# Source rows gathered after the first table, destination numbers over the direct edges' rows, memberships and words moved

### What does this kernel compute?

```python
h = relu(layernorm(x))
feat = concatenate([h[src], h[dst]], axis=1)          # 8192 x 2048
e_hh = relu(feat[:256] @ W_hh + b_hh)                 # two tiles of 128 edges
e_oo = relu(feat[256:1536] @ W_oo + b_oo)             # ten tiles
e_ho = relu(feat[1536:] @ W_ho + b_ho)                # 52 tiles
logit = concatenate([e_hh, e_oo, e_ho]) @ W_a + b_a
ex = exp(logit - segment_max(logit, dst)[dst])
den = segment_sum(ex, dst)
z = segment_sum((ex / den[dst])[:, None] * h[src], dst)
...                                                   # node products, second layer
```

### What was edited?

The destination numbers get four buffers instead of six, which lie over `h_edge` instead of `rows`; the last four loads are issued by GpSimd instead of ScalarE. GpSimd gathers the source side of the first five tiles when the first table (source side) is stored and the destination side later; the gathers into `h_edge` wait for the last membership. VectorE builds four memberships a chunk (chunks 4 to 11) instead of two (4 to 19), splits the edge weights at chunk 8 and reads the words, seven registers instead of fourteen, at chunk 19; TensorE reads its words ahead of the direct edges' transposes. In the second round of spans two of four subtractions for `hn_lo` move behind the round.

```diff
-        ROWS, REPS = 5, 6
+        ROWS, REPS = 5, 4
         rows, at = sb("rows", [P, ROWS, 2, D], F32)
-        dst_rep, _ = sb("dst_rep", [P, REPS, CE], I32, over=at)
         h_edge, at = sb("h_edge", [P, 2, TILE_HH, D], F32)
+        dst_rep, _ = sb("dst_rep", [P, REPS, CE], I32, over=at)
...
         def span_code(eng, words, n):
             sp = n % SPANS
-            code = (words[n // SPANS * WORDS + sp // 2] >> (12 * (sp % 2))) & 4095
-            return eng.snap(code & 63), eng.snap(code >> 6)
+            word, low = words[sp // 2], 12 * (sp % 2)
+            if n < SPANS:
+                code = (word >> low) & 4095
+                return eng.snap(code & 63), eng.snap(code >> 6)
+            return eng.snap((word >> low) & 63), eng.snap((word >> (low + 6)) & 63)
...
-            def fetch(i):
+            def fetch(i, sides=range(2)):
...
-                for side in range(2):
+                for side in sides:
                     pool.indirect_dma_start(out=rows[:, slot, side, :], ...
...
+            for r in range(REPS, NC):
+                pool.wait_ge(member_done, r - REPS + 1)
+                dst_rep_load(pool, r)
+            for s in range(STAGE):
+                pool.wait_ge(stored[s], 16)
+            pool.wait_ge(words_ready, 1)
+            for i in range(ROWS):
+                fetch(i, (0,))
+            pool.wait_ge(member_done, NC)
             pool.wait_ge(h_out, 16)
             for side in range(2):
                 for r in range(TILE_HH):
...
             for i in range(TE):
                 if i and kind_of(i) != kind_of(i - 1):
                     tables_stored(kind_of(i))
-                fetch(i)
+                fetch(i, (1,) if i < ROWS else range(2))
...  # ScalarE
-                if c == 11:
-                    for r in range(REPS, NC):
-                        act.wait_ge(member_done, r - REPS + 1)
-                        dst_rep_load(r)
...  # VectorE
             span_words()
-            split3(w_col, ids_f[:, 2, :])
-            for i0, t0, n in RUNS:
-                dve.tensor_copy(dst_q[:, t0:t0 + n], ids_f[:, 1, i0:i0 + n])
-            step(dve.memset(w_col[:, :, 0:1], 1.0))
             step(dve.memset(lifted[:, :, :], 0.0))
-            dve.wait_ge(words_ready, 1)
-            words = [dve.value_load(pair_word[0:1, q % WORDS:q % WORDS + 1], min_val=0, max_val=4096 ** 2 - 1)
-                     for q in range(2 * WORDS)]
...
             for c in range(4, C_BOT):
                 if c not in RAW:
                     lo(c)
-                if c < 20:
-                    for part in (2 * (c - 4), 2 * (c - 4) + 1):
-                        build_member(part // B, part % B)
+                if c - 4 < NC:
+                    for b in range(B):
+                        build_member(c - 4, b)
...
+                if c == 8:
+                    split3(w_col, ids_f[:, 2, :])
+                    ...
                 if c == 19:
                     whole_features(4)
                     evacuate(1)
                     whole_features(6)
+                    dve.wait_ge(words_ready, 1)
+                    words = [dve.value_load(pair_word[0:1, q:q + 1], ...) for q in range(WORDS)]
...
             for n in range(SPANS):
                 spread(SPANS + n, e_col)
-                if n % 2 == 0 and 4 <= n < 4 + 2 * B:
-                    ...
+                if n in (6, 10):
+                    first_lo(n // 4 - 1)
...
             for s in range(B):
                 low_of(adjT_lo, s, bank[s][:, :], adjT_hi, adjT_hi_done, s + 1, adjT_lo_done)
+            for b in range(2, B):
+                first_lo(b)
...  # TensorE
+            pe.wait_ge(words_ready, 1)
+            words = [pe.value_load(pair_word[0:1, q:q + 1], ...) for q in range(WORDS)]
+
             transpose_edges(0)
...
-            pe.wait_ge(words_ready, 1)
-            words = [pe.value_load(pair_word[0:1, q % WORDS:q % WORDS + 1], ...)
-                     for q in range(2 * WORDS)]
-
             pe.wait_ge(hh_raw_done, K)
```

More of the change, by code:

```diff
@@ L172, in build @@
         span_row, _ = sb("span_row", [1, 6, 2 * WORDS], F32, over=lift_at + T * 4)
-        in_reach = [sb(f"in_reach{r}", [1, SPANS, T], F16, over=rows_at + REPS * CE * 4 + r * SPANS * T * 2)[0] for r in range(2)]
+        in_reach = [sb(f"in_reach{r}", [1, SPANS, T], F16, over=rows_at + (ROWS - 2) * 2 * D * 4 + r * SPANS * T * 2)[0] for r in range(2)]
         pair_word, _ = sb("pair_word", [1, WORDS], I32)
@@ L215, in build @@
         ids_in = sem("ids_in"); wa_in = sem("wa_in")
-        dst_in = [sem(f"dst_in{s}") for s in range(REPS)]
+        dst_in = [sem(f"dst_in{c}") for c in range(NC)]
         bias_in = [sem(f"bias_in{s}") for s in range(2)]
@@ L305, in fetch_lift, with dst_rep_load @@
             eng.dma_start(lift[:, :], lift_row[c].rearrange("t p -> (t p)").partition_broadcast(P)).then_inc(lift_in, 16)
+        def dst_rep_load(eng, c):
+            i0 = c * CT
+            for p0, t0, n in RUNS:
+                a, z = max(i0, p0), min(i0 + CT, p0 + n)
+                if a < z:
+                    t = t0 + a - p0
+                    eng.dma_start(dst_rep[:, c % REPS, (a - i0) * P:(z - i0) * P],
+                                  dst[t * P:(t + z - a) * P].partition_broadcast(P)).then_inc(dst_in[c], 16)
         def tile_at(q):
@@ L468, in _ @@
         def _(act):
[L469 to L476, removed]
             def hi(c):
@@ L509, in _ @@
             for c in range(REPS):
-                dst_rep_load(c)
+                dst_rep_load(act, c)
             hi(3)
@@ L652, in build_member @@
                 if b == 0:
-                    dve.wait_ge(dst_in[c % REPS], 16 * dst_loads(c))
+                    dve.wait_ge(dst_in[c], 16 * dst_loads(c))
                 ins = dve.tensor_scalar(member[:, b, c * CE:(c + 1) * CE], dst_rep[:, c % REPS, :],
@@ L659, in dst_loads @@
             def dst_loads(c):
[L660 to L664, removed]
+                return sum(max(c * CT, p0) < min(c * CT + CT, p0 + n) for p0, t0, n in RUNS)
             def norm_stats(blocks, arrived=None):
@@ L843, in _ @@
                 done = max(done, EDGES_BY[c])
+                if c == 8:
+                    split3(w_col, ids_f[:, 2, :])
+                    for i0, t0, n in RUNS:
+                        dve.tensor_copy(dst_q[:, t0:t0 + n], ids_f[:, 1, i0:i0 + n])
+                    step(dve.memset(w_col[:, :, 0:1], 1.0))
                 if c in (17, 18):
@@ L849, in _ @@
                     whole_features(6)
+                    dve.wait_ge(words_ready, 1)
+                    words = [dve.value_load(pair_word[0:1, q:q + 1], min_val=0, max_val=4096 ** 2 - 1) for q in range(WORDS)]
                 if c == 35:
@@ L936, in _, with first_lo @@
                     split3(e_col, ex[:, :])
+            def first_lo(b):
+                dve.wait_ge(hn_hi_done, b + 1)
+                dve.tensor_tensor(hn_lo[:, b, :], hf[:, b, :], hn_hi[:, b, :].bitcast(F32), ALU.subtract
+                                  ).then_inc(hn_lo_done, 1)
             for n in range(SPANS):
                 spread(SPANS + n, e_col)
-                if n % 2 == 0 and 4 <= n < 4 + 2 * B:
[L941 to L944, removed]
+                if n in (6, 10):
+                    first_lo(n // 4 - 1)
             def out_sums():
@@ L1130, in transpose_edges @@
                     ins.then_inc(hhT_ready, 1)
+            pe.wait_ge(words_ready, 1)
+            words = [pe.value_load(pair_word[0:1, q:q + 1], min_val=0, max_val=4096 ** 2 - 1) for q in range(WORDS)]
             transpose_edges(0)
@@ L1208, in node_maxima @@
                 ins.then_inc(me_done, 1)
-            pe.wait_ge(words_ready, 1)
-            words = [pe.value_load(pair_word[0:1, q % WORDS:q % WORDS + 1], min_val=0, max_val=4096 ** 2 - 1)
-                     for q in range(2 * WORDS)]
             pe.wait_ge(hh_raw_done, K)
```

### What did one profiled run look like?

One profiled execution on the slowest core, in us unless ns is written; L12 is line 12 of the kernel. 1 busy time (PEld: TensorE's weight loads), 2 busy tenths in 40 slices (PEclk: granted clock), 3 DMA queues, 4 the chain that ended last, 5 costly groups with the idle time before them and its releaser, 6 DMA issues.

```text
span 609.6 us, 7403 instructions
## 1 busy us (share of the span) xinstructions
PE 541.2 (89%) x2425; PEld 352.1 (58%) x2425; DVE 417.3 (68%) x744; ACT 213.3 (35%) x283; POOL 163.8 (27%) x157
## 2 busy tenths in 40 slices
PE   3868999999999979897339997898997999989996
PEld 2757888644444434342114444686665888868885
DVE  6948557447868799859397869755684277787134
ACT  3520427499463452100100157111444073216200
POOL 3110000177765375553267430000000101121000
PEclk9998999999999998999859999866998999999999
DMA  8975551599999999999969995140000736204002
GB/s 335 380 291 172 178 208 63 180 371 410 410 412 415 409 386 406 414 409 411 409 201 412 409 410 213 36 165 11 2 2 2 276 95 234 85 2 138 1 34 104
DMA packets 43780, 144.81 MB, mean 238 GB/s; under 512 B 5536, under 2 KB 5856, under 8 KB 43744
## 3 DMA queue, kind: packets, MB, share of 16 engines
q1 hardware_dynamic: 22000, 69.22, 30.9%
q0 software_dynamic: 18560, 67.13, 28.1%
q10 hardware_dynamic: 3184, 7.99, 3.5%
HBM read 131.70 MB, written 12.62 MB: 237 GB/s over the span
## 4 chain that ended last, share of the span: by engine, by line
PE 40%; DVE 24%; DMA 17%; issue 6%; POOL 5%; ACT 5%; DVEq 2%; ACTq 1%; POOLq 0%
PE banks L1080 19%; DMA rows<-table,ids_i 13%; PE banks L1243 7%; PE banks L1172 6%; DVE masked L791 5%; POOL rows L435 5%; DVE rows L769 5%; DVE rows L770 4%; PE banks L1260 3%; PE banks L1190 3%; DMA lift_row<-liftT 2%; ACT pick_src L553 2%; ACT pick_src L557 1%; DMA lift<-lift_row 1%; DVE stats L671 1%
## 5 line engine op out<-in xcount | busy, mean ns | idle before, releaser
L435 POOL DMA_INDIRECT rows<-table,ids_i x124 | 140.4, 1132 | 183.6 <-DMA table<-stage 86.4
L1100 PE MATMUL banks<-w_raw,fT_raw 128*128 128x512 f32 x384 | 168.4, 598 | 10.1 <-DMA w_raw<-in_L_gnn_W_hn_dram 3.9
L1100 PEld LDWEIGHTS banks<-w_raw,fT_raw 128*128 128x128 f32 x384 | 73.0, 192 | 104.9 <-issue 92.3
L769 DVE TENSOR_TENSOR rows<-rows 128x1024 f32<-128x1024 f32 x62 | 75.7, 1220 | 47.2 <-DMA rows<-table,ids_i 47.0
L681 DVE TENSOR_TENSOR w_lo<-w_raw,w_hi 128x1024 fp32r<-128x1024 f32 x40 | 48.4, 1223 | 57.1 <-ACT w_hi L484 47.5
L1080 PE MATMUL banks<-w_hi,fT_hi 128*128 128x512 f32 x200 | 78.7, 393 | 8.1 <-DVE w_lo L681 7.2
L1080 PE MATMUL banks<-w_lo,fT_hi 128*128 128x512 f32 x200 | 78.3, 392 | 0.0
L1080 PE MATMUL banks<-w_hi,fT_lo 128*128 128x512 f32 x200 | 78.3, 391 | 0.0
L770 DVE SCALAR_TENSOR_TENSOR rows<-rows,wa_rep 128x1024 f32<-128x1024 f32 x62 | 76.0, 1225 | 2.1
L1143 PE MATMUL banks<-w_raw,fT_raw 128*128 128x512 f32 x128 | 58.4, 619 | 19.5 <-DVE xf L823 19.5
L484 ACT ACTIVATE w_hi<-w_raw 128x1024 fp32r<-128x1024 f32 x40 | 41.7, 1056 | 86.9 <-PE banks L1080 72.9
(11 more groups left out here) (164 smaller groups left out, 619.1 us busy)
## 6 DMA issues: line engine op xcount, KB each, us to landing
w_raw<-in_L_gnn_W_ho_dram SPq DMA_DIRECT2D x16, 512.0 KB, 7.7
table<-stage SPq DMA_DIRECT2D x32, 256.0 KB, 7.6
w_raw<-in_L_gnn_W_oo_dram SPq DMA_DIRECT2D x16, 512.0 KB, 6.8
w_raw<-in_L_gnn_W_on_dram SPq DMA_DIRECT2D x16, 512.0 KB, 5.5
w_raw<-in_L_gnn_W_hn_dram SPq DMA_DIRECT2D x16, 512.0 KB, 6.7
w_raw<-in_L_gnn_W_hh_dram SPq DMA_DIRECT2D x16, 512.0 KB, 7.3
w_raw<-in_L_gnn_W_dram SPq DMA_DIRECT2D x8, 512.0 KB, 3.9
lift<-lift_row ACTq DMA_DIRECT2D x7, 512.0 KB, 8.0
```

The lines of the kernel that those rows point to most:

```text
L435: pool.indirect_dma_start(out=rows[:, slot, side, :], out_offset=None, in_=table[kind][side], in_offset=bass.IndirectOffsetOnAxis(ap=ids_i ...
L769: step(dve.tensor_tensor(rows[:, r, 0, :], rows[:, r, 0, :], rows[:, r, 1, :], ALU.add))
L1100: ins = pe.matmul(bank[j][:, :], fT_raw[:, k, m * P:(m + 1) * P], w_raw[:, c % SLOTS, n * H:(n + 1) * H], start=(k == 0), stop=(k == K - 1))
```

### How long did it take before?

| | |
|---|---|
| Time, median of 3 runs | 614.83 us (609.78 to 616.64) |
| Profiled execution, its own time | 611.59 us |
| Its span | 609.6 us |
| TensorE busy | 541.2 us (89%) |
| VectorE busy | 417.3 us (68%) |
| ScalarE busy | 213.3 us (35%) |
| GpSimd busy | 163.8 us (27%) |
| DMA | 144.81 MB, mean 238 GB/s |
| Chain that ended last, by engine | PE 40%, DVE 24%, DMA 17%, issue 6%, POOL 5%, ACT 5% |

### Did it help?

The edit saved 2.8% of the run time.

The changed kernel takes 598.70 us (median of 4 runs, 596.21 to 599.89) where the kernel before took 614.11 us beside it: a ratio of 0.972, 95% interval 0.967 to 0.978, about 15.4 us less. The profiled execution took 599.89 us, its span is 597.4 us.

The account below looks back on a forecast made before the run. It took TensorE's early stop and later the full DMA engines (410 GB/s) as bounds: 8.6 and 6.4 us, some 15 us, of which 12 to 13 reach the end. 614.8 - 12.8 = 602.0 us, range 593 to 610.

Parts of the forecast that it names:

- The gap: First table's products: without value loads and weight split TensorE doesn't stop, 7.2 us of wait plus 1.4 us of clock, about 8.6.
- The memberships: VectorE's early chunks: four builds instead of two, with a remainder some 4 us, fit inside a chunk's 5.4 us of TensorE.
- the forecast's way to a slower kernel: GpSimd's four number loads land late, TensorE stops four times some 7 us: 634 us; slower had chance 0.04.
- The early gathers: Five source tiles, 2.6 MB, gathered in a stretch of 84 GB/s, take 6.4 us off the full stretch at 410 GB/s.
- the limit: Top products' evacuation waits for TensorE too, which gains only 8.6 us, so 12 to 13 of 15 us reach the end.
- both terms: TensorE going on without its early stop, about 8.6 us, and source tiles gathered early, 6.4 us.
- TensorE's moved word reads: Behind the direct edges' products: 3.13 us of word loading, moved ahead, counted among what helps the end.

### Why the prediction had the side right and one limit wrong

The kernel went from 614.11 to 598.70 us, a ratio of 0.972 (0.967 to 0.978); 602.0 us was forecast, in a range of 593 to 610. The main cause is two parts: VectorE's weight split and word reads left the early gap in which TensorE waited 7.16 us, and five tiles' source rows were gathered while the DMA engines had room. With both put back and all else of the change kept, the kernel took 616.25 us, 1.001 of the time before (0.998 to 1.005). With the late gathers alone put back it took 606.65 us, with the early split and words alone put back 603.42 us.

**The gap, forecast at 8.6 us, was sized well.** The first table's products ended 8.75 us earlier (114.70 to 105.95 us). Of this 7.16 us is the wait, and about 1.5 us the clock: the 288 matmuls behind the gap took 67.02 us, while 384 without a gap took 87.40 us, 0.2276 us each, which makes 65.5 us for 288. The granted clock of the 20 us from 48 us on was 0.93 behind the gap (0.50, the level of 1.2 GHz, from 48 to 50 us, and 1.00, 2.4 GHz, from 52 us on) and 1.00 throughout where TensorE hadn't stood idle. The Trainium skill's page "TensorE: Matmul & The Clock Gate" (Part 1, What's actually happening) states the same two levels, the lower for an idle array; the trace agrees, with 0.50 behind the idle 7.16 us.

**The memberships held their pace.** Four a chunk with one remainder were estimated at 4 us inside 5.4 us of TensorE; the first remainders came 3.8 us apart and TensorE ran from 18.71 to 106.11 us without a wait. The last four loads of destination numbers, now issued by GpSimd, were the forecast's way to a slower kernel, if they came late; they didn't stall TensorE.

**The early gathers were mis-sized, and put in the wrong stretch.** The forecast took their bytes alone, 2.6 MB at 410 GB/s, 6.4 us, and had them run where 84 GB/s were moved, at 92 to 115 us. They ran earlier, at 68 to 92 us, in a stretch of 230 GB/s that rose to 339 GB/s. With them put back late alone, the direct edges' products start 9.6 us later, and the stretch up to the top products' evacuation is 9.7 us longer in one execution of each; the medians differ by 8.0 us. By bytes the 9.7 us are 6.0 us of gathered rows, 1.7 us of weight loads that otherwise come behind that stretch, and 2.0 us of a lower mean rate, 397 instead of 402 GB/s. What lowers the rate wasn't tried. The full stretch itself runs at 410 GB/s. The Trainium skill's page "DMA: Bandwidth & Descriptors" (Where 436 GB/s comes from) names about 358 GB/s, a core's half share of its HBM, as what binds a transfer between HBM and SBUF; this program on one core went above that share, so the measurement decides.

**The step that failed was the limit.** The forecast said that the top products' evacuation waits for TensorE, which gains only 8.6 us, so that 12 to 13 us would reach the end. Before the change VectorE had no idle time ahead of that evacuation at 282.35 us: it was the late one, behind its edges, which last waited for gathered rows at 270.18 us, and TensorE didn't hold it:

```profile
228.60 22.42 PE L1100 MATMUL banks<-w_raw,fT_raw 128*128 128x512 f32 x48 [3.88 <-DVE stage L803]
...
270.18 1.23 DVE L769 TENSOR_TENSOR rows<-rows 128x1024 f32<-128x1024 f32 x1 [1.19 <-DMA rows<-table,ids_i]
...
282.35 3.67 DVE L823 TENSOR_TENSOR xf<-banks,bias 128x512 f32<-128x512 f32 x6
```

After the change the same two steps of VectorE stand 18.5 us earlier. The wait for rows is in the chain that ended last, the evacuation in the timeline of VectorE:

```profile
239.39 12.29 DMA rows<-table,ids_i
251.70 1.24 DVE rows L774
```

```profile
263.87 3.67 DVE L821 TENSOR_TENSOR xf<-banks,bias 128x512 f32<-128x512 f32 x6
```

So the evacuation could move by both terms, 18.5 us, to 263.87 us, and the direct edges' products behind it by 18.25 us. TensorE was also held up by VectorE before, 3.88 us at the second table's last evacuation, and isn't any more. From the count of the top products' records, 96, of which 48 lie behind a wait for weights (until 253.26 us before, 239.89 us after), we estimate that TensorE was done with them at about 274 us before and 262 us after: it was some 8 us ahead of the evacuation and is less than 2 us ahead now.

The forecast's limit does show one evacuation earlier, at the second table's last. There VectorE now waits for TensorE, bank by bank, and is done 14.7 us earlier (231.45 to 216.71 us), though its edges just ahead ended 18.5 us earlier. The last of these banks after the change:

```profile
216.02 0.69 DVE L808 TENSOR_TENSOR stage<-banks,bias 128x512 f32<-128x512 f32 x1 [0.17 <-PE banks L1109]
```

VectorE's waits for gathered rows between there and the top products fall from 8.5 to 4.8 us, and the 18.5 us are back.

**TensorE's moved word reads, 3.13 us, are worth little.** With them alone put back, in one run of 601.42 us, the way from VectorE's first span to the maxima's products is 21.64 us instead of 21.28 us: VectorE's order of spans, direct edges and last maxima sets this place.

**What the forecast left out** took some of the gain back in the profiled executions: of 18.25 us at the direct edges 12.2 us are left at the end. From the maxima's products to the second layer's features it is 73.4 us before and 76.5 us after. The clock alone doesn't explain this: over that way 0.84 was granted before and 0.83 after, and with the late gathers alone put back it takes 76.1 us at 0.84. The register arithmetic of the second round of spans and two subtractions that the change moved lie there and weren't put back, so the cause stays open. One set of feature products behind it took 17.32 us before, at a granted clock of 1.00, and 18.90 us after, at 0.91; this doesn't follow the change, as it took 17.30 us with TensorE's word reads alone put back. These two are 4.6 us of it. In the medians 15.4 us remain, as the profiled execution before, 611.59 us, lies below its median and the one after, 599.89 us, above. That the forecast of 602.0 us came within 3.3 us is in part luck: a limit set too low and one term too small made up for a loss that it didn't have.

### What carries over to other kernels?

When a stage has two limits, look which engine has no idle time ahead of the meeting point: that one is late, and the other's gain is no limit to it, as long as it stays ahead. Register reads and small tables are work like any other: put them where their engine waits anyway, not between two things that the bottleneck needs. Transfers that can start while the DMA engines have room shorten a full stretch behind, here by 9.7 us in the profiled executions, where their bytes alone were worth 6.4 us and the rest is only partly explained.

### What did the runs show of the hardware?

The fourteen register reads of VectorE left 9.00 us without a busy instruction, by our estimate 0.64 us each; the profile calls that "issue", and a page of busy times doesn't show it. On TensorE fourteen reads left 3.13 us and seven, at their new place, 2.91 us, so the price there didn't halve with their number. TensorE's clock in the span stage fell to the lower level at other places in each profiled execution. The way from the maxima to the features took between 73.3 and 77.1 us in the six kernels, at mean granted clocks of 0.81 to 0.88, the longest at the lowest clock; but at 0.84 it took 73.4 us in the kernel before and 76.1 us with the late gathers put back, so the clock isn't all of it. The windows of the changed kernel, across that stage (columns: stretch, us, busy time of PE, PEld, DVE, ACT and POOL, granted clock, share of the DMA engines, GB/s):

```profile
379.30:393.30 14.00, 14.00 (x279) 11.79 (x279) 5.62 (x21) 1.19 (x5) 0.00 (x0) 0.50 0.42 140
393.30:413.30 20.00, 18.15 (x99) 13.25 (x99) 13.59 (x59) 4.65 (x14) 0.00 (x0) 0.88 0.09 37
413.30:433.30 20.00, 17.58 (x110) 12.55 (x109) 13.35 (x47) 10.21 (x24) 1.39 (x2) 1.00 0.02 2
433.30:455.70 22.40, 18.45 (x96) 12.65 (x93) 10.00 (x34) 6.50 (x16) 0.00 (x0) 0.85 0.00 1
```

and of the kernel before:

```profile
396.00:410.00 14.00, 13.89 (x290) 11.64 (x291) 6.74 (x26) 1.71 (x6) 0.00 (x0) 0.65 0.40 136
410.00:430.00 20.00, 18.42 (x84) 13.45 (x85) 12.30 (x56) 4.13 (x12) 0.00 (x0) 0.74 0.10 39
430.00:450.00 20.00, 18.20 (x114) 13.32 (x113) 14.79 (x51) 10.21 (x24) 1.38 (x2) 1.00 0.01 3
450.00:469.50 19.50, 15.86 (x93) 11.66 (x92) 10.49 (x33) 6.53 (x16) 0.00 (x0) 0.91 0.01 1
```
